# Perceiver layer with hard cross-attention: the whole context in SBUF instead of a ring of seven slots

**Profiler page.** The page is one execution under the profiler, slowest core; times in us unless marked ns, Lnnn a source line. Parts: engine busy times, 40 slices in busy tenths (PEclk is TensorE's granted clock), DMA queues, the critical chain, the costliest instruction groups (busy, mean ns, idle before and its releaser), DMA issues.

```text
span 87.3 us, 1513 instructions
## 1 busy us (share of the span) xinstructions
PE 77.5 (89%) x472; PEld 57.6 (66%) x472; DVE 63.1 (72%) x157; ACT 31.1 (36%) x71; POOL 43.7 (50%) x53
## 2 busy tenths in 40 slices
PE   4998599996699997979599999999999998999980
PEld 3753467764678695656386846898945777888760
DVE  0543897899999999797999995424956565496640
ACT  6017561660643347364443020013996101500010
POOL 5504799978599357998799005771000050000050
DMA  1999998989987999989899600200000000000002
GB/s 30 290 388 416 412 350 246 343 266 312 314 283 244 283 325 371 376 233 361 276 320 385 224 13 8 60 0 0 0 0 8 0 0 0 4 0 8 0 0 60
DMA packets 5669, 15.73 MB, mean 180 GB/s; under 512 B 1130, under 2 KB 1664, under 8 KB 5536
## 3 DMA queue, kind: packets, MB, share of 16 engines
q1 hardware_dynamic: 5472, 15.46, 51.2%
q0 software_dynamic: 48, 0.13, 0.5%
q10 hardware_dynamic: 144, 0.07, 0.3%
HBM read 15.53 MB, written 0.13 MB: 179 GB/s over the span
## 4 chain that ended last, share of the span: by engine, by line
POOL 34%; issue 30%; DVE 18%; PE 14%; POOLq 1%; DVEq 0%
POOL ctx_lo L286 26%; DVE at L635 6%; DVE top L652 5%; PE bank L567 3%; DVE ctx_lo L641 3%; PE bank L541 2%; POOL decay L300 2%; PE bank L441 2%; PE bank L558 2%; POOL gamma_pow L306 1%; POOL mem L290 1%; PE bank L397 1%; PE bank L391 1%; PE bank L573 1%; PE bank L545 1%
## 5 line engine op out<-in xcount | busy, mean ns | idle before, releaser
L286 POOL TENSOR_TENSOR ctx_lo<-ctx_sb,ctx_hi 128x896 fp32r<-128x896 f32 x16 | 34.0, 2138 | 9.7 <-ACT ctx_hi L333 9.7
L333 ACT ACTIVATE ctx_hi<-ctx_sb 128x896 fp32r<-128x896 f32 x20 | 19.1, 953 | 21.7 <-DMA ctx_sb<-in_ctx_chunks 21.6
L652 DVE MAX8 top<-bank 128x8 f32<-128x448 f32 x28 | 17.4, 620 | 2.4 <-PE bank L441 2.3
L441 PE MATMUL bank<-ctx_hi,qp_hi 128*128 128x448 f32 x40 | 14.4, 441 | 5.2 <-DVE ctx_lo L641 2.6
L391 PE MATMUL bank<-idle 128*128 128x256 bf16 x120 | 17.7, 291 | 1.1 <-DVE idle L611 1.1
L635 DVE FIND_INDEX8 at<-top,bank 128x8 uint32<-128x448 f32 x28 | 17.4, 621 | 0.0
L391 PEld LDWEIGHTS bank<-idle 128*128 128x128 bf16 x120 | 12.2, 106 | 4.4 <-issue 1.2
L441 PEld LDWEIGHTS bank<-ctx_hi,qp_hi 128*128 128x128 f32 x40 | 7.0, 188 | 10.9 <-POOL ctx_lo L286 5.0
L441 PE MATMUL bank<-ctx_sb,qp_t 128*128 128x448 f32 x32 | 13.4, 541 | 0.3 <-DVE qp_t L618 0.3
L278 POOL TENSOR_TENSOR rstd<-var_eps,neg_half 128x1 f32<-128x1 f32 x3 | 1.7, 561 | 23.3 <-DVE var_eps L596 23.3
L441 PE MATMUL bank<-ctx_hi,qp_lo 128*128 128x448 f32 x40 | 11.4, 366 | 0.0
(11 more groups left out here) (111 smaller groups left out, 76.8 us busy)
## 6 DMA issues: line engine op xcount, KB each, us to landing
ctx_sb<-in_ctx_chunks SPq DMA_DIRECT2D x28, 448.0 KB, 4.7
w_sb<-in_weights SPq DMA_DIRECT2D x1, 1536.0 KB, 7.7
row_bias_sb<-in_row_bias SPq DMA_DIRECT2D x1, 384.0 KB, 7.3
wq_sb<-in_wq SPq DMA_DIRECT2D x1, 256.0 KB, 3.1
x_sb<-in_x SPq DMA_DIRECT2D x1, 128.0 KB, 2.0
da_sb<-in_down_aux SPq DMA_DIRECT2D x1, 100.0 KB
out<-y SPq DMA_DIRECT2D x1, 64.0 KB, 1.5
out<-y ACTq DMA_DIRECT2D x1, 64.0 KB, 1.6
```

What stands on the lines that cost most here:

```text
L286: pool.tensor_tensor(ctx_lo[:, j, :], ctx_sb[:, s, :], ctx_hi[:, j, :].bitcast(F32), ALU.subtract)\
L333: act.activation(ctx_hi[:, j, :], ctx_sb[:, s, :], ACT.Copy).then_inc(ctx_hi_done, 1)
L441: last = pe.matmul(score_bank[s][:, 0:CHUNK], query[:, k, :], chunk[:, k * CHUNK:(k + 1) * CHUNK], start=(i == 0), stop=(i == n - 1))
L652: dve.max(top8[:, t, :], scores_of(t)).then_inc(top8_done, 1)
```

**Starting point.**

| what | value |
|---|---|
| time, median of 3 runs | 90.22 us (89.69 to 90.4) |
| the profiled execution | 89.45 us, its span 87.3 us |
| TensorE clock granted | 1.0 of full speed |
| busy over the span | PE 77.5 us, DVE 63.1, POOL 43.7, ACT 31.1 |
| loads, first issue to last of `ctx_sb` | 1.74 to about 40.4 us |
| DMA in the scan (5 to 50 us) | share 0.84 to 1.02, 255 to 402 GB/s |
| DVE busy in the scan, 20:25 / 35:40 / 45:50 us | 5.00 / 3.79 / 5.00 of 5.00 us |
| MAX8 and FIND_INDEX8, mean of one | 620 and 621 ns |
| first and last MAX8 start | 10.60 and 51.01 us |
| `best_row` on VectorE, gather on GpSimd | 52.90, 53.38 us |

**Task.**

```python
x = x + xattn(layernorm(x), ctx, Wq, Wkv, Wc)    # 128 x 256, ctx 12544 x 256
x = x + attn(layernorm(x), Wq, bq, ..., gamma)   # 16 heads, causal, scores times decay
x = x + ffn(layernorm(x), W, b, lora ...)        # W plus a product of four small matrices

def xattn(q, kv, Wq, Wkv, Wc):
    qp = q @ Wq.T
    scores = qp @ kv.T                           # 128 x 12544
    idx = argmax(scores, axis=-1)                # one context row for each query
    mem = kv[idx]
    mk, mv = split(mem @ Wkv.T)
    ...                                          # 16-head softmax over the 128 rows of mem
    return out @ Wc.T
```

**Modification.** All of the context gets its own place in SBUF (`ctx_sb` has 12,544 x 2 elements in each partition), each of the 28 units has a semaphore of its own, and all 28 loads are issued one behind the other without a wait. The loops over turns on SP, GpSimd, ScalarE and TensorE are unrolled. The units and the engine of each residual are as before. `ctx_hi` and `ctx_lo` become rings of six slots over the split units, so ScalarE now waits for the scores of the split unit six back. Scores use eight PSUM banks instead of seven. The table of chunk ends `last_left` is written by 28 memsets instead of one iota. The buffers `probs`, `probs_t` and `scores2` of the layers behind the scan lie in the space of the context.

```diff
-CHUNK = 448
-NCHUNK = CTX // CHUNK
-SLOTS = 7
-TURNS = NCHUNK // SLOTS
-SPLIT = (1, 2, 3, 5, 6)
-NSPLIT = len(SPLIT)
-DVE_LO = 2
-POOL_LO = tuple(s for s in SPLIT if s != DVE_LO)
-LO_AHEAD = 2
+BANK = 512
+BANKS = 8
+UNITS = 28 * (448,)
+START = tuple(sum(UNITS[:u]) for u in range(len(UNITS)))
+NUNIT = len(UNITS)
+LOW_BY = 4 * "FPDPFPP"
+SPLIT = tuple(u for u in range(NUNIT) if LOW_BY[u] != "F")
+BY_POOL = tuple(u for u in SPLIT if LOW_BY[u] == "P")
+BY_DVE = tuple(u for u in SPLIT if LOW_BY[u] == "D")
+SLOTS = 6
+LOAD_ORDER = tuple(range(NUNIT))
+SEGMENTS = tuple((u,) for u in range(NUNIT))
+NSEG = len(SEGMENTS)
+PLACE_AT_ONCE = NSEG - 1
+LOW_BEFORE = {2: 0, 9: 7, 16: 14, 23: 21}
...
-        ctx_sb = sb("ctx_sb", [P, SLOTS, KC * CHUNK])
+        ctx_sb = sb("ctx_sb", [P, KC * CTX])
...
-        ctx_hi = sb("ctx_hi", [P, NSPLIT, KC * CHUNK], F32R)
-        ctx_lo = sb("ctx_lo", [P, NSPLIT, KC * CHUNK], F32R)
+        ctx_hi = sb("ctx_hi", [P, SLOTS, KC * BANK], F32R)
+        ctx_lo = sb("ctx_lo", [P, SLOTS, KC * BANK], F32R)
...
-        probs = sb("probs", [L, GROUPS, HG * L])
-        probs_t = sb("probs_t", [L, GROUPS, HG * L])
+        probs, probs_t, scores2 = (ctx_sb[:, i * GROUPS * HG * L:(i + 1) * GROUPS * HG * L]
+                                   .rearrange("p (g n) -> p g n", g=GROUPS) for i in range(3))
...
+        def ctx_of(u):
+            return ctx_sb[:, KC * START[u]:KC * (START[u] + UNITS[u])]
+
+        def segment_of(u):
+            return next(t for t, units in enumerate(SEGMENTS) if u in units)
+
+        def scores_of(t):
+            u = SEGMENTS[t][0]
+            return twin[u % BANKS // 2][:, u % 2 * BANK:u % 2 * BANK + sum(UNITS[v] for v in SEGMENTS[t])]
+
...
-            for s in range(SLOTS):
-                sp.dma_start(ctx_sb[:, s, :], ctx_chunks[s]).then_inc(ctx_in[s], 16)
-            with sp.Fori(1, TURNS) as turn:
-                for s in range(SLOTS):
-
-                    sp.wait_ge(scores_in_psum, turn * SLOTS + (s + 1 - SLOTS))
-                    sp.dma_start(ctx_sb[:, s, :].unsqueeze(1), ctx_chunks[bass.ds(turn * SLOTS + s, 1)]
-                                 .rearrange("a p n -> p a n")).then_inc(ctx_in[s], 16)
+            for u in LOAD_ORDER:
+                if u == 0:
+                    block_of_ctx = ctx_first
+                elif u < NUNIT - 2:
+                    block_of_ctx = ctx_units[u - 1]
+                else:
+                    block_of_ctx = ctx_last[u - (NUNIT - 2)]
+                sp.dma_start(ctx_of(u), block_of_ctx).then_inc(ctx_in[u], 16)
...
-            pool.iota(last_left[:, :], pattern=[[-CHUNK, NCHUNK]], base=CTX - 1, channel_multiplier=0,
-                      allow_small_or_imprecise_dtypes=True).then_inc(last_left_ready, 1)
+            for t, units in enumerate(SEGMENTS):
+                pool.memset(last_left[:, t:t + 1], float(CTX - 1 - START[units[0]])).then_inc(last_left_ready, 1)
...
-            with pool.Fori(0, TURNS) as turn:
-                for s in POOL_LO:
-                    j = SPLIT.index(s)
-                    pool.wait_ge(ctx_hi_done, turn * NSPLIT + j + 1)
-                    pool.tensor_tensor(ctx_lo[:, j, :], ctx_sb[:, s, :], ctx_hi[:, j, :].bitcast(F32), ALU.subtract)\
-                        .then_inc(ctx_lo_by_pool, 1)
+            for u in BY_POOL:
+                i = SPLIT.index(u)
+                pool.wait_ge(ctx_hi_done, i + 1)
+                pool.tensor_tensor(ctx_lo[:, i % SLOTS, 0:KC * UNITS[u]], ctx_of(u),
+                                   ctx_hi[:, i % SLOTS, 0:KC * UNITS[u]].bitcast(F32), ALU.subtract).then_inc(ctx_lo_by_pool, 1)
...
-            def split_hi(j, turn):
-
-
-                s = SPLIT[j]
-                act.wait_ge(ctx_in[s], turn * 16 + 16)
-                act.activation(ctx_hi[:, j, :], ctx_sb[:, s, :], ACT.Copy).then_inc(ctx_hi_done, 1)
-
             normed_t1(0)
-            with act.Fori(0, TURNS) as turn:
-                for j in range(NSPLIT):
-                    split_hi(j, turn)
+            for i, u in enumerate(SPLIT):
+                act.wait_ge(ctx_in[u], 16)
+                if i >= SLOTS:
+                    act.wait_ge(scores_in_psum, SPLIT[i - SLOTS] + 1)
+                act.activation(ctx_hi[:, i % SLOTS, 0:KC * UNITS[u]], ctx_of(u), ACT.Copy).then_inc(ctx_hi_done, 1)
...
-            with pe.Fori(0, TURNS) as turn:
-                for s in range(SLOTS):
-
-                    pe.wait_ge(bank_free, turn * SLOTS + s + 1)
-                    if s in SPLIT:
-
-                        j = SPLIT.index(s)
-                        pe.wait_ge(qp_lo_done, 1)
-                        if s == DVE_LO:
-                            pe.wait_ge(ctx_lo_by_dve, turn + 1)
-                        else:
-                            pe.wait_ge(ctx_lo_by_pool, turn * len(POOL_LO) + POOL_LO.index(s) + 1)
-                        pairs = ((qp_hi, ctx_hi[:, j, :]), (qp_lo, ctx_hi[:, j, :]), (qp_hi, ctx_lo[:, j, :]))
+            for u in range(NUNIT):
+                if u >= BANKS:
+                    pe.wait_ge(segment_read, segment_of(u - BANKS) + 1)
+                if u in SPLIT:
+                    i = SPLIT.index(u)
+                    pe.wait_ge(qp_lo_done, 1)
+                    if u in BY_DVE:
+                        pe.wait_ge(ctx_lo_by_dve, BY_DVE.index(u) + 1)
                     else:
-                        pe.wait_ge(ctx_in[s], turn * 16 + 16)
-                        pairs = ((qp_t, ctx_sb[:, s, :]),)
-                    n = len(pairs) * KC
-                    for i in range(n):
-                        query, chunk = pairs[i // KC]
-                        k = i % KC
-                        last = pe.matmul(score_bank[s][:, 0:CHUNK], query[:, k, :], chunk[:, k * CHUNK:(k + 1) * CHUNK],
-                                         start=(i == 0), stop=(i == n - 1))
-                    last.then_inc(scores_in_psum, 1)
-
-
-
-            pe.wait_ge(bank_free, NCHUNK + 1)
+                        pe.wait_ge(ctx_lo_by_pool, BY_POOL.index(u) + 1)
+                    hi, lo = ctx_hi[:, i % SLOTS, :], ctx_lo[:, i % SLOTS, :]
+                    pairs = ((qp_hi, hi), (qp_lo, hi), (qp_hi, lo))
+                else:
+                    pe.wait_ge(ctx_in[u], 16)
+                    pairs = ((qp_t, ctx_of(u)),)
+                n = len(pairs) * KC
+                for m in range(n):
+                    query, part = pairs[m // KC]
+                    k = m % KC
+                    last = pe.matmul(bank[u % BANKS][:, 0:UNITS[u]], query[:, k, :], part[:, k * UNITS[u]:(k + 1) * UNITS[u]],
+                                     start=(m == 0), stop=(m == n - 1))
+                last.then_inc(scores_in_psum, 1)
+
+
+
+            pe.wait_ge(segment_read, segment_of(3 * BANKS - 1) + 1)
...
-            def scores_of(t):
-                return score_bank[t % SLOTS][:, 0:CHUNK]
-
             def best_place(t):
                 dve.wait_ge(top8_done, t + 1)
-                dve.max_index(at8[:, t, :], top8[:, t, :], scores_of(t)).then_inc(bank_free, 1)
-
-            def split_lo(turn):
-
-                j = SPLIT.index(DVE_LO)
-                dve.wait_ge(ctx_hi_done, turn * NSPLIT + j + 1)
-                dve.tensor_tensor(ctx_lo[:, j, :], ctx_sb[:, DVE_LO, :], ctx_hi[:, j, :].bitcast(F32), ALU.subtract)\
-                    .then_inc(ctx_lo_by_dve, 1)
-
-            for t in range(NCHUNK):
-                for turn in range(TURNS):
-                    if t == max(turn * SLOTS + DVE_LO - LO_AHEAD, 0):
-                        split_lo(turn)
-
-                if t == NCHUNK - 1:
+                dve.max_index(at8[:, t, :], top8[:, t, :], scores_of(t)).then_inc(segment_read, 1)
+
+            for t, units in enumerate(SEGMENTS):
+                for u in BY_DVE:
+                    if LOW_BEFORE[u] == t:
+                        i = SPLIT.index(u)
+                        dve.wait_ge(ctx_hi_done, i + 1)
+                        dve.tensor_tensor(ctx_lo[:, i % SLOTS, 0:KC * UNITS[u]], ctx_of(u),
+                                          ctx_hi[:, i % SLOTS, 0:KC * UNITS[u]].bitcast(F32), ALU.subtract).then_inc(ctx_lo_by_dve, 1)
+
+                if t == PLACE_AT_ONCE:
                     best_place(t - 1)
-                dve.wait_ge(scores_in_psum, t + 1)
+                dve.wait_ge(scores_in_psum, units[-1] + 1)
                 dve.max(top8[:, t, :], scores_of(t)).then_inc(top8_done, 1)
-                if 0 < t < NCHUNK - 1:
+                if 0 < t < PLACE_AT_ONCE:
                     best_place(t - 1)
-
-            dve.wait_ge(top8_done, NCHUNK)
+                if PLACE_AT_ONCE <= t < NSEG - 1:
+                    best_place(t)
+
+            dve.wait_ge(top8_done, NSEG)
             dve.tensor_reduce(score_max[:, :], top8[:, :, 0], AX_X, ALU.max).then_inc(score_max_done, 1)
-            best_place(NCHUNK - 1)
-
-            dve.wait_ge(last_left_ready, 1)
+            best_place(NSEG - 1)
+
+            dve.wait_ge(last_left_ready, NSEG)
```

(52 more changed lines are left out.)

**After the run.** The edit saved 2.7% of the run time.

The changed kernel takes 86.57 us (median of 10 runs, 85.5 to 87.28), the kernel before on the same chips 89.4 us (88.15 to 90.4): a ratio of 0.973, 95% interval 0.967 to 0.979. The medians are of all executions; some executions fall into a slower state, and the ratios leave these out. The profiled execution took 86.63 us with a span of 84.9 us, against 89.45 and 87.3 before.

What follows compares the result with a forecast made beforehand. The prediction took VectorE's chunk work (1.13 us each, 28 chunks) and residuals to bound the scan, the tail unchanged. Gains 1.7 + 0.5 + 0.2 - 0.4 = 2.0 us took 90.22 to 88.2 us, range 86.4 to 90.2.

Steps and rivals of the forecast that it cites:

- Faster loads can win only VectorE's gaps: Context scan: VectorE is busy nearly throughout and waits only 2.3 us for scores, so faster loads gain only its idle gaps.
- The third turn, 1.7 us: Scan, VectorE's residual at 30.35 to that at 41.05: takes 10.70 us where the work needs 9.0, about 1.7 us to win.
- VectorE's residuals, 0.5 us: Scan: VectorE's three later residuals, meeting GpSimd's, take 2.05 us each, 6.15 against 6.65 before, a gain of 0.5 us.
- The early stage, a loss of 0.4 us: Start of the scan: 0.4 us taken off the gain for a denser early stage.
- Unrolled loops and eighth bank, 0.2 us: Scan: unrolled loops and the eighth PSUM bank together give perhaps 0.2 us.
- the memsets: GpSimd, early in the kernel: the 28 small memsets fall into its idle time.
- The way to the other side: Scan: three full residual collisions, and full load queues or code fetch costing 2 us, end at about 92 us.

**Why the direction was right and the gain too small.**

The forecast was a gain of 2.0 us, from 90.22 to 88.2 us. The gain was 2.8 us, from 89.4 to 86.57 us; the other 0.8 us between 88.2 and 86.57 are the kernel before, whose median over ten executions is 89.4 and not 90.22 us.

**The main cause** is that the loads no longer wait. In the ring, a load was issued only when the slot's scores were done, and landed 4.7 us later (median). That held back ScalarE's rounding and behind it GpSimd's subtractions of the rounded chunk (the residuals): 6.4 us of gaps from its second residual on. With all loads issued at once they come at 404 to 408 GB/s, at 448 KB each one every 1.13 us. ScalarE still waits for them, but 12.6 us instead of 19.5, and that is early enough for GpSimd, which works from 11 to 45 us without a gap. With nothing but the pacing of the loads put back (a load from the eighth on waits for the scores of the chunk seven places back), the kernel took 88.88 us against 86.44 us for the changed one on the same chip, 0.983 against 0.963 of the kernel before: 1.8 us by the ratios, 2.4 us by the medians. Eight profiles stand in one table (us; the last column sums VectorE's later three residuals and its waits for scores from 10 to 52 us):

| kernel | GpSimd, first residual to end of last | last MAX8 starts | span | residuals + waits |
|---|---|---|---|---|
| before | 40.4 | 51.01 | 87.3 | 6.65 + 2.3 = 9.0 |
| before, again | 41.0 | 50.90 | 87.7 | 3.2 + 4.3 = 7.5 |
| changed, with paced loads (eight banks) | 40.4 | 50.60 | 87.1 | 5.1 + 2.3 = 7.4 |
| changed, with paced loads and seven banks | 39.9 | 51.09 | 87.4 | 6.5 + 1.8 = 8.3 |
| changed | 36.5 | 48.58 | 84.9 | 3.8 + 1.9 = 5.7 |
| changed, again | 36.5 | 48.21 | 84.5 | 3.7 + 2.0 = 5.7 |
| changed, one residual a chunk earlier | 36.6 | 48.15 | 84.5 | 5.1 + 0.7 = 5.8 |
| changed, seven loads ahead of the rest | 36.5 | 48.27 | 84.6 | 4.6 + 0.9 = 5.5 |

Four profiles with paced loads end the scan at 50.6 to 51.1 us, four with early ones at 48.2 to 48.6, whatever else differs. The other executions whose span is on record do not overlap either: with paced loads the spans are 86.1 us or more, with early loads 85.6 us or less.

**"Faster loads can win only VectorE's gaps": right on what is not the price, wrong on where the gain lay.** The prediction said that ScalarE's 19.5 us of waiting for loads is not the price. They shrank by 6.9 us and GpSimd's chain by 4 us, while the time fell by 2.4 us in the profiles and 2.8 us in the medians. But VectorE's waits for scores fell only from 2.3 to 1.9 us between these profiles. The larger part came from its own residuals, which no longer waited long for GpSimd.

**The third turn, 1.7 us: right in the first pair of profiles only.** The seven chunks between VectorE's third and fourth residual took 41.05 - 31.34 = 9.71 us before and 40.02 - 32.00 = 8.02 us after: 1.69 us. In the second pair they took 8.92 and 8.01 us: 0.9 us.

**VectorE's residuals, 0.5 us: the term that was mis-sized.** The prediction took each of the later three at 2.05 us, half an operation of GpSimd's as waiting plus 1 us. From the start of each to the start of what follows, the three took 6.42 us before and 3.57 after, so 2.85 us were won. The rule behind the term held (a residual of VectorE that meets a running operation of GpSimd ends 0.95 us after that one's end); the average did not. When GpSimd works without gaps, the point of meeting is no longer random: each meeting lines up the two engines, then four GpSimd operations (8.3 us) run beside seven chunks of VectorE (8.0 to 8.1 us), so the next residual comes 0.2 to 0.3 us ahead of a GpSimd end. Both profiles of the changed kernel have it. It covers the second and third of the meetings; the first, 1.44 and 1.37 us in these two, took 2.27 us in the kernel with seven loads ahead of the rest, and the two behind it were 1.15 and 1.20 us again.

**The early stage, a loss of 0.4 us: too small in this pair, and largely scatter.** The first maximum came 1.1 us later and the first turn took 0.9 us longer, 2.0 us together, so 1.69 + 2.85 - 2.0 - 0.1 = 2.4 us; the 0.1 us are the second and fourth turn. But the late start is none of the change's doing: a second profile of the kernel before rounds its first chunk at 7.30 us and has its first maximum at 11.28, a second profile of the changed kernel at 7.40 and 11.38. The first profile of the kernel before, with 6.62 and 10.60, was the odd one; the seven others round first at 7.12 to 7.72 us. The longer first turn goes with a dip of TensorE's clock (the changed kernel, window of 10 to 15 us: its length, the busy times of PE, its weight loads, DVE, ACT and POOL, the granted clock, DMA share, GB/s):

```profile
10.00:15.00 5.00, 4.03 (x12) 3.68 (x13) 3.55 (x5) 2.85 (x3) 4.80 (x3) 0.66 1.03 413
```

The mean of 0.66 mixes the levels of 2.4 and 1.2 GHz, after TensorE had waited 2.5 us for GpSimd's first residual. The second profile of the kernel before has 0.66 in this stretch as well, so it is not the change that brings it. In the three profiles with 0.66 the first turn took 9.8 to 9.9 us, in the four others with the same order of work, all at 1.00, it took 8.9 to 9.0 us.

**A deeper fault.** Adding up waits and residuals of VectorE turn by turn, from one profile, treats them as separate gains. They change from run to run. In the second pair of profiles the residuals cost 0.5 us more after than before (3.49 against 2.97 us, since none of the three had waited for GpSimd in that profile of the kernel before), and what was won were 3.4 us in turns two to four, where the prediction had 1.7. The two profiles of the kernel before ended the scan within 0.1 us of each other, though the residuals took 3.45 us less in the second: its first maximum came 0.7 us later, and the chunks between the residuals took 2.7 us longer, 2.0 us of it waits for scores. That second one is a single and rather long execution (89.89 us), so the near tie itself may be chance. With early loads what counts is when GpSimd's residuals come. Whether VectorE's first of the three meetings took 1.37 or 2.27 us, it ended at 22.63 or 22.67 us, and with one residual put a chunk earlier, which made the three 1.4 us longer, the kernel took 85.98 us beside 86.44. From the second meeting to the third, GpSimd needs 40.23 - 31.08 = 9.15 us between the starts of the operations that follow the meetings, VectorE 40.02 - 30.93 = 9.09 us between its residuals: the two go in step. The end of GpSimd's chain moved from 48.0 or 49.3 to 45.3 or 44.9 us. A sum from that chain, with VectorE's own work of 1.13 us a chunk as the floor, would probably have given more than 2.0 us; that is argued, not run.

**Unrolled loops and eighth bank, 0.2 us: not settled; the memsets: as foreseen.** With paced loads and eight banks the unrolled kernel took 88.88 us against 90.15 us for the kernel before, by the ratio 1.7% or 1.5 us less; with seven banks it took 89.59 against 88.9 us on another chip, which tells no difference. So between nothing and 1.5 us of the gain may belong to these parts. The 28 memsets, 0.99 us of GpSimd, end before 3.4 us in its idle time.

**The way to the other side, code and first loads held up by full queues and three full collisions: not seen.** Holding back all loads after the seventh until the scores of the first chunk were there left the start where it was (7.42 against 7.40 us), and none of the three later residuals in the changed kernel took more than 1.44 us.

**What to carry to other kernels.**

A ring of buffers that waits for the last consumer puts the whole round trip of a load (here 4.7 us) into the loop, and what it costs shows as gaps of the engine behind it, even if the busiest engine hardly waits. Where several engines hand on to each other, follow the busy one's suppliers and ask how their whole chain gets shorter; the busy engine's waits and its slowed operations vary from run to run (6.65 + 2.3 us and 3.2 + 4.3 us in two profiles of the same kernel), so size the gain by both together and from more than one profile.

**What the runs showed of the hardware.**

A VectorE subtraction of 128 x 896 elements that reads two SBUF operands takes 1.07 us alone or when it gets in first; if one of GpSimd (2.1 us) is running, it ends 0.95 us after that one's end, up to 2.96 us in all. If VectorE gets in first, GpSimd's record grows from 2.1 us, up to 3.00 us. MAX8 and FIND_INDEX8 on PSUM stayed at 0.60 to 0.63 us through all of this. I had expected such meetings to average out over half an operation (about 1 us of waiting); between two engines that both work without gaps they settled on one phase instead: 0.20 to 0.27 us of waiting at the second and third meeting in both profiles of the changed kernel.
